# Last pair of a causal attention kernel: quantised values as two one-sided parts that TensorE adds while it turns them, the last block in two halves, and GpSimd adding the last two units

## The chip, the cores and the metric

One core of one Trainium2 chip runs the whole kernel. The metric is the time of one execution on the device in microseconds (us). The core has TensorE (PE: matrix products; its weight loads are listed as PEld), VectorE (DVE), ScalarE (ACT), GpSimd (POOL) and SyncE (SP, which here only issues DMAs). Each engine works through its own list of instructions in order, and the engines wait for one another through semaphores.

## The reference

x is 2048 rows of 128 numbers. The shapes of the arrays are Wq, Wk, Wv [128, 1024], Wo [1024, 128], 16 heads of 64.

```python
def _layernorm(x): return (x - mean(x)) / sqrt(var(x) + 1e-5)

def attn(x, Wq, Wk, Wv, Wo, bo):
    q, k, v = (x @ W, split into 16 heads of 64)
    logits = q @ k.T / 8 + causal mask
    return softmax(logits) @ v (heads joined) @ Wo + bo

def ffn(x, ternary_weight, bias, act_scale):
    scale = jnp.maximum(act_scale, 1e-05)
    x_int = jnp.clip(jnp.round(x / scale), -127, 127)
    x_dq = jnp.nan_to_num(x_int * scale, nan=0.0, posinf=10000.0, neginf=-10000.0)
    w = ternary_weight.astype(jnp.float32) - 1.0
    return x_dq @ w.T + bias

x = x + attn(_layernorm(x), Wq, Wk, Wv, Wo, bo)
x = x + ffn(_layernorm(x), ternary_weight, bias, act_scale)
```

## The kernel before

The 16 heads are worked as 8 pairs (heads A and B). The 2048 query rows are 4 blocks of 512 columns (four tiles of 128). A unit (b, j) is query block b against key tile j, for both heads. There are 40 units in a pair: 4, 8, 12 and 16 for blocks 0 to 3. For each unit TensorE makes the scores (lines 765 and 768, written transposed into `st`), ScalarE takes the exponential into `probs` (line 938, a ring of 5 buffers), GpSimd zeroes the triangle of a unit on the diagonal (`affine_select`, line 1356), and TensorE multiplies with v into `o_ps` (line 786). The softmax's sums are gathered by adding the `probs` of a block's units into `acc`: head A by GpSimd (line 1381), head B by VectorE (line 1110) in blocks 2 and 3. The exponential of unit u waits until unit u-5 has been added, since it takes that buffer. A product of `acc` with ones gives the sums over the partitions.

The order is written out by hand. One loop of steps s per pair drives all engines: step s belongs to unit u = s. On TensorE an odd step holds the scores of its unit, an even one the scores of its unit and then the values (line 786) of the two units before. Tables hang further work on steps: `LAST_EVENTS`, `LAST_ROOTS`, `LAST_WORK` and `LAST_HELP` (lines 104 to 122) do so for the last pair, in which the second half of the reference runs behind the attention, block by block. For block b it goes so: attention is added to x (`out`), VectorE takes mean and variance (`measure`: lines 1128, 1133), ScalarE the root (line 911, which needs a table load where an exponential came before), VectorE inverts it (`invert`: lines 1145 to 1150, 1175), ScalarE (and, in block 3, VectorE too, for two of four tiles) normalises (lines 918, 400), VectorE divides by the scale and rounds by adding a large number (line 1191), and then clips (`clip`, lines 1205 to 1211). For NaN to become 0, `clip` writes only where a value equals itself: a buffer is cleared to zero first (line 1183), ScalarE makes an unclipped copy (`probe`, line 927), VectorE compares it with itself (line 1210) and copies under that predicate (line 1211). TensorE turns the result (`qturn`, line 725: four 128x128 transposes into one bank), ScalarE copies it out (line 906), TensorE multiplies with the ternary weights (`prod`, line 730), VectorE adds x (line 1046), and a DMA stores the block (line 607). `add_bias` (line 1219) adds the second bias into x beforehand.

Block 3 cannot begin before the attention's last unit. There the sums are made per query row: `end_sums` (lines 800 and 807) takes `acc` up to key tile j = 13 and the last two units (j = 14, 15) straight from `probs`, by products with a column of ones: 14 products, that is 28 instructions, as each 32-bit product is issued twice. The `heads` event (line 669) multiplies `o_raw` with Wo, and VectorE scales and adds (line 1037) with the reciprocals of the sums (line 1031).

## Time and profile before

| | us |
|---|---|
| median of 3 runs | 876.07 |
| lowest, highest | 875.12, 878.71 |
| the profiled execution, its own time | 875.25 |
| its span in the profile | 873.5 |
| PE busy | 839.9 (96%) |
| DVE busy | 715.2 (82%) |
| POOL busy | 497.4 (57%) |
| ACT busy | 388.6 (44%) |

The span runs from the first to the last instruction of the profiled execution; 1.75 us of its time lie around it. Busy shares are means over the whole span. The last pair's work on which this change acts lies behind 800 us, so that the rows below are nearly all from there.

### The profile page before, as it was taken

How to read it: one execution, taken by the hardware profiler on the slowest of the kernel's cores; microseconds unless marked ns; L12 is line 12 of the kernel's file. 1: busy time of each engine (PE TensorE's matmuls, PEld its weight loads, DVE VectorE, ACT ScalarE, POOL GpSimd, SP SyncE). 2: the span in 40 equal slices, each digit the busy share in tenths (PEclk: the TensorE clock that was granted, in tenths of full speed). 3: DMA queues.
4: the chain of work that ended last, by engine and by line, in shares of the span. 5: the costliest groups of instructions: out<-in, count | busy, mean ns of one | idle time of the engine just before them, and what ended most of it. 6: DMA issues, size and time to landing. Idle time of an engine off the chain costs nothing.

```text
span 873.5 us, 13103 instructions
## 1 busy us (share of the span) xinstructions
PE 839.9 (96%) x3957; PEld 503.5 (58%) x3957; DVE 715.2 (82%) x1706; ACT 388.6 (44%) x568; POOL 497.4 (57%) x472
## 2 busy tenths in 40 slices
PE   4898999999999999999999999999999999999984
PEld 3555555666556555656665665656655565555544
DVE  6877989787886989778887789878887789868895
ACT  4544344445434434444443434444434444336662
POOL 5755547654566456665467546674466554765650
PEclk9999999999999999999999999999999999999995
DMA  3213351233304341243302342052212334020000
GB/s 88 49 26 79 75 156 33 58 84 76 70 14 102 92 113 38 53 102 73 74 13 68 85 102 89 13 129 63 68 29 60 90 73 121 23 64 1 13 12 25
DMA packets 40264, 56.71 MB, mean 65 GB/s; under 512 B 6913, under 2 KB 17153, under 8 KB 39681
## 3 DMA queue, kind: packets, MB, share of 16 engines
q1 hardware_dynamic: 40192, 55.86, 26.3%
...
q14 instruction: 40, 0.32, 0.1%
...
## 4 chain that ended last, share of the span: by engine, by line
PE 87%; DVE 5%; POOL 4%; issue 2%; ACT 1%; DMA 0%; POOLq 0%; DVEq 0%; ACTq 0%
PE o_ps L786 27%; PE max L749 17%; PE st L765 14%; PE st L768 14%; PE misc L714 3%; POOL acc L1381 3%; PE misc L691 3%; PE misc L642 2%; PE misc L644 2%; PE misc L643 2%; PE misc L655 1%; PE misc L657 1%; PE misc L656 1%; DVE part_max L1079 1%; POOL probs L1356 1%
## 5 line engine op out<-in xcount | busy, mean ns | idle before, releaser
L1381 POOL TENSOR_TENSOR acc<-acc,probs 128x512 f32<-128x512 f32 (+2 forms) x254 | 337.4, 1328 | 196.0 <-ACT probs L938 181.5
L938 ACT ACTIVATE probs<-st 128x1024 f32<-128x1024 f32 (+1 forms) x320 | 281.2, 896 | 363.2 <-PE st L768 359.1
L1079 DVE TENSOR_REDUCE part_max<-max 128x1 f32<-128x512 f32 x384 | 253.8, 682 | 48.1 <-PE max L749 45.6
L786 PE MATMUL o_ps<-probs,v 128*64 128x512 f32 (+3 forms) x1280 | 271.2, 542 | 3.5 <-POOL probs L1356 2.9
L1110 DVE TENSOR_TENSOR acc<-acc,probs 128x512 f32<-128x512 f32 (+2 forms) x190 | 165.7, 872 | 1.9 <-POOL probs L1356 0.9
L786 PEld LDWEIGHTS o_ps<-probs,v 128*64 128x64 f32 x1280 | 76.6, 136 | 130.3 <-issue 87.1
L1377 POOL TENSOR_TENSOR acc<-probs 128x512 f32<-128x512 f32 (+2 forms) x32 | 54.5, 1704 | 89.1 <-ACT probs L938 89.1
L1356 POOL TENSOR_SCALAR_AFFINE_SELECT probs<-probs 128x256 f32<-128x256 f32 x128 | 62.0, 484 | 51.7 <-ACT probs L938 51.6
L1084 DVE TENSOR_REDUCE part_max<-max 128x1 f32<-128x256 f32 (+1 forms) x188 | 76.6, 407 | 9.5 <-PE max L749 9.0
L1085 DVE CUSTOM_DVE_ANT_0 junk<-max,mask_qk 128x128 f32<-128x128 f32 x252 | 70.1, 278 | 4.6 <-PE max L749 4.5
L1006 DVE TENSOR_TENSOR stage<-misc,stage 128x512 fp32r<-128x512 f32 x56 | 38.6, 690 | 41.8 <-ACT stage L884 41.3
L765 PE MATMUL st<-qx_1a,kx_1a 128*128 128x512 f32 (+2 forms) x160 | 60.3, 377 | 0.0
L765 PE MATMUL st<-qx_0a,kx_0a 128*128 128x512 f32 (+2 forms) x160 | 59.1, 370 | 0.0
L765 PE MATMUL st<-qx_1b,kx_1b 128*128 128x512 f32 (+2 forms) x160 | 58.4, 365 | 0.0
L765 PE MATMUL st<-qx_0b,kx_0b 128*128 128x512 f32 (+2 forms) x160 | 58.3, 364 | 0.0
L749 PE MATMUL max<-kx_0a,qx_0a 128*128 128x512 f32 (+2 forms) x158 | 54.2, 419 | 3.5 <-DVE part_max L1079 2.7
L749 PE MATMUL max<-kx_1a,qx_1a 128*128 128x512 f32 (+2 forms) x160 | 54.0, 416 | 0.0
L749 PE MATMUL max<-kx_0b,qx_0b 128*128 128x512 f32 (+2 forms) x158 | 51.4, 401 | 0.7 <-DVE part_max L1079 0.3
L749 PE MATMUL max<-kx_1b,qx_1b 128*128 128x512 f32 (+2 forms) x160 | 51.0, 400 | 0.0
L749 PEld LDWEIGHTS max<-kx_1b,qx_1b 128*128 128x128 f32 x160 | 27.4, 188 | 28.0 <-issue 11.7
L749 PEld LDWEIGHTS max<-kx_0a,qx_0a 128*128 128x128 f32 x158 | 28.0, 193 | 25.7 <-issue 12.9
L1054 DVE STREAM_TRANSPOSE recip<-misc 128x512 f32<-128x512 f32 x31 | 22.2, 716 | 24.2 <-PE misc L692 24.2
...
## 6 DMA issues: line engine op xcount, KB each, us to landing
...
```

What stands on the lines that cost most here:

```text
L749: pe.matmul(to[:, 0:w], qx[pair.parity][h][:, BLOCK * b + P * r:BLOCK * b + P * (r + 1)], kx[pair.parity][h][:, BLOCK * ch:BLOCK * ch + w] ...
L765: pe.matmul(to[:, c0:BLOCK], kx[pair.parity][h][:, keys], qx[pair.parity][h][:, BLOCK * b + c0:BLOCK * (b + 1)], start=True, stop=False, s ...
L768: mm = pe.matmul(to[:, c0:BLOCK], ky[pair.parity][h][:, keys], qy[b % 2][h][:, c0:BLOCK], start=False, stop=True, skip_group_check=True)
L786: mm = pe.matmul(o_ps[HEAD * h:HEAD * (h + 1), c0:BLOCK], v_sb[pair.parity][:, j, HEAD * h:HEAD * (h + 1)], probs[u % RING][:, h, c0:BLOCK ...
L938: act.activation(probs[u % RING][:, :, c0:BLOCK], st_ps[u % 2][:, :, c0:BLOCK], ACT.Exp, scale=SCALE).then_inc(probs_done, 1)
L1079: dve.tensor_reduce(part_max[:, b, row, ch:ch + 1], logits[:, :], AX.X, ALU.max).then_inc(max_taken, 1)
L1084: dve.tensor_reduce(part_max[:, b, row, b:b + 1], logits[:, 0:P * r], AX.X, ALU.max)
L1085: dve.tensor_tensor_reduce(out=junk[row % 2][:, :], in0=logits[:, P * r:P * (r + 1)], in1=mask_qk[:, :], scale=1.0, scalar=LOWEST, op0=ALU ...
L1110: dve.tensor_tensor(to[:, c0:BLOCK], to[:, c0:BLOCK], probs[u % RING][:, B, c0:BLOCK], ALU.add).then_inc(acc_shared, 1)
L1356: pool.affine_select(out=tile, in_=tile, compare_op=ALU.is_ge, fill=0.0, base=0, pattern=[[0, 2], [1, P]], channel_multiplier=-1).then_inc ...
L1377: pool.tensor_tensor(to[:, :, c0:BLOCK], probs[(u - 1) % RING][:, heads, c0:BLOCK], probs[u % RING][:, heads, c0:BLOCK], ALU.add).then_inc ...
L1381: pool.tensor_tensor(to[:, :, c0:BLOCK], to[:, :, c0:BLOCK], probs[u % RING][:, heads, c0:BLOCK], ALU.add).then_inc(acc_pool, 1)
```

## The change

It touches the last pair only, apart from two constants that are made at the start.

- `clip` makes three values in place of five: the rounded number times the scale (`unclipped`), its part above zero limited by `top` = min(127 x scale, 1e4), and its part below zero limited by `bottom` = -`top`. As a NaN gives 0 in neither or both limits, the zeroed buffer, the `probe` and the predicate go away. `qturn` multiplies each of the two parts with the identity, as ordinary products into the same bank, which adds them: 8 products in place of 4 transposes per block.
- In block 3, turning, copying out, product, adding and storing are each done in two halves of 256 columns, in two banks.
- VectorE stops adding at j = 13. GpSimd adds units j = 14 and 15 for both heads once the last triangle is zeroed, and `end_sums` multiplies `acc` alone (8 products), after the values of both last units.
- The table with the root function is loaded at step 41. The bias of block 2 moves from step 45 to behind the last `clip`. `round` 2 moves from step 37 to 38, and ScalarE's normalising of block 2 from step 36 to 37.

```diff
-    29: ("round", 1), 31: ("measure", 2), 32: ("clip", 1), 35: ("invert", 2), 37: ("round", 2), 39: ("clip", 2),
-    43: ("measure", 3), 45: ("bias", 2), 46: ("invert", 3), 47: ("round", 3), 48: ("clip", 3),
+    29: ("round", 1), 31: ("measure", 2), 32: ("clip", 1), 35: ("invert", 2), 38: ("round", 2), 39: ("clip", 2),
+    43: ("measure", 3), 46: ("invert", 3), 47: ("round", 3), 48: ("clip", 3),
 }
 LAST_HELP = {
-    20: ("normalise", 0), 23: ("probe", 0), 28: ("normalise", 1), 30: ("probe", 1), 36: ("normalise", 2),
-    38: ("probe", 2), 46: ("normalise", 3), 47: ("probe", 3),
+    20: ("normalise", 0), 28: ("normalise", 1), 37: ("normalise", 2), 41: ("root set", 3), 46: ("normalise", 3),
 }
 PER_PAIR = {"k": BLOCKS, "q": BLOCKS, "v": TILES // 4, "shift": BLOCKS, "sum": BLOCKS, "out": BLOCKS,
             "qturn": 0, "prod": 0, "xturn": 0, "sums": 0, "heads": 0}
...
-        unclipped, clipped, quant_even, quantT = (
+        unclipped, above_even, below_even, quantT = (
             v_sb[0].rearrange("p t c -> p (t c)")[:, BLOCK * n:BLOCK * (n + 1)] for n in range(4))
-        quant = [quant_even, w_raw.rearrange("p n c -> p (n c)")]
+        above = [above_even, w_raw.rearrange("p n c -> p (n c)")]
+        below = [below_even, yT[:, 0:BLOCK]]
 
         ACC_POOL = [PER_BLOCK * (b + 1) - 1 for b in range(BLOCKS)]
...
         def acc_ready_to(eng, pair, j):
 
-            wait(eng, acc_shared, shared_count(pair, BLOCKS - 1, j))
+            wait(eng, acc_shared, shared_count(pair, BLOCKS - 1, min(j, LAST_BY_VECTOR)))
             wait(eng, acc_pool, pair.count(ACC_POOL_PAIR, ACC_POOL0[BLOCKS - 1] + j))
 
         def wait_probs(eng, pair, u):
+
+        def last_banks(kind, arg):
+
+            if arg < BLOCKS - 1:
+                return [(last_bank(kind, arg), slice(0, BLOCK))]
+            second = {"qturn": st_ps[0][:, 0, :], "prod": st_ps[1][:, 0, :]}[kind]
+            return [(last_bank(kind, arg), slice(0, BLOCK // 2)), (second, slice(BLOCK // 2, BLOCK))]
...
-                        sp.wait_ge(drained["prod"], arg + 1)
-                        ts = slice(PER_BLOCK * arg, PER_BLOCK * (arg + 1))
-                        sp.dma_start(out_dram[:, ts, :], xn[:, ts, :]).then_inc(out_done, 16)
+                        for n, (_, at) in enumerate(last_banks(kind, arg)):
+                            sp.wait_ge(drained["prod"], arg + n + 1)
+                            ts = slice(PER_BLOCK * arg + at.start // P, PER_BLOCK * arg + at.stop // P)
+                            sp.dma_start(out_dram[:, ts, :], xn[:, ts, :]).then_inc(out_done, 16)
                     if kind in ("k", "q"):
                         place(kind, of, arg)
...
+                                      stop=False, skip_group_check=True)
+                    pe.wait_ge(quant_done, 2 * arg + 2)
+                    for to, at in last_banks(kind, arg):
+                        for c in range(at.start, at.stop, P):
+                            mm = pe.matmul(to[:, c:c + P], below[arg % 2][:, c:c + P], ident[:, :], start=False,
+                                           stop=True, skip_group_check=True)
+                        mm.then_inc(filled[kind], 1)
                 elif kind == "prod":
                     pe.wait_ge(twt_done, 1)
-                    for r in range(PER_BLOCK):
-                        mm = pe.matmul(last_bank(kind, arg)[:, P * r:P * (r + 1)], quantT[:, P * r:P * (r + 1)], twT[:, :],
-                                       start=True, stop=True, skip_group_check=True)
-                    mm.then_inc(filled[kind], 1)
+                    for n, (to, at) in enumerate(last_banks(kind, arg)):
+                        pe.wait_ge(drained["qturn"], arg + n + 1)
+                        for c in range(at.start, at.stop, P):
+                            mm = pe.matmul(to[:, c:c + P], quantT[:, c:c + P], twT[:, :], start=True, stop=True,
+                                           skip_group_check=True)
+                        mm.then_inc(filled[kind], 1)
 
             def wo_loads(pair):
                 return 16 * (pair.index // 2 + 1)
...
@@ -789,26 +803,17 @@
                                    skip_group_check=True)
                 mm.then_inc(values_done, 1)
 
-            def end_sums(pair, part):
-
-                first, b = UNIT0[BLOCKS - 1], BLOCKS - 1
-                if part == 0:
-                    acc_ready_to(pe, pair, LAST_ADDED)
-                    pe.wait_ge(probs_done, UNITS * PAIRS - 1)
-                    for r in range(PER_BLOCK):
-                        for h in (A, B):
-                            pe.matmul(st_ps[0][:, 0, PER_BLOCK * h + r:PER_BLOCK * h + r + 1],
-                                      acc[b % 2][:, h, P * r:P * (r + 1)], ones[:, 0:1], start=(r == 0 and h == A),
-                                      stop=False, skip_group_check=True)
-                j = LAST_ADDED + 1 + part
-                wait_probs(pe, pair, first + j)
-                for r in range(j - PER_BLOCK * b, PER_BLOCK):
+            def end_sums(pair):
+
+                b = BLOCKS - 1
+                pe.wait_ge(probs_done, UNITS * PAIRS - 1)
+                for r in range(PER_BLOCK):
+                    acc_ready_to(pe, pair, max(LAST_BY_VECTOR, PER_BLOCK * b + r))
                     for h in (A, B):
                         mm = pe.matmul(st_ps[0][:, 0, PER_BLOCK * h + r:PER_BLOCK * h + r + 1],
-                                       probs[(first + j) % RING][:, h, P * r:P * (r + 1)], ones[:, 0:1], start=False,
-                                       stop=(part == 1), skip_group_check=True)
-                if part == 1:
-                    mm.then_inc(filled["sums"], 1)
+                                       acc[b % 2][:, h, P * r:P * (r + 1)], ones[:, 0:1], start=True, stop=True,
+                                       skip_group_check=True)
+                mm.then_inc(filled["sums"], 1)
 
             pe.wait_ge(consts, 1)
             for n, e in enumerate(BEFORE):
...
                     act.mul(shift[arg % 2][:, :], misc[0:2 * PER_BLOCK, 0:P], -1.0).then_inc(drained["shift"], 1)
                 elif kind == "qturn":
-                    act.wait_ge(filled["qturn"], arg + 1)
                     wait(act, filled["prod"], arg or None)
-                    act.copy(quantT[:, :], last_bank(kind, arg)[:, :]).then_inc(drained["qturn"], 1)
+                    for n, (to, at) in enumerate(last_banks(kind, arg)):
+                        act.wait_ge(filled["qturn"], arg + n + 1)
+                        act.copy(quantT[:, at], to[:, at]).then_inc(drained["qturn"], 1)
 
             def take_root(ts, n):
 
...
-                        probe(b)
+                    elif work == "root set":
+                        act.activation(warm[:, :], eps[:, :], ACT.Sqrt)
                 for kind, of, arg in events_at(pair, s):
                     event(kind, of, arg)
 
...
-                    dve.wait_ge(filled["prod"], arg + 1)
-                    dve.tensor_tensor(xn[:, ts, :], last_bank(kind, arg).rearrange("p (t d) -> p t d", d=DIM), x_sb[:, ts, :],
-                                      ALU.add).then_inc(drained["prod"], 1)
+                    for n, (bank_of, at) in enumerate(last_banks(kind, arg)):
+                        part = slice(ts.start + at.start // P, ts.start + at.stop // P)
+                        dve.wait_ge(filled["prod"], arg + n + 1)
+                        dve.tensor_tensor(xn[:, part, :], bank_of[:, at].rearrange("p (t d) -> p t d", d=DIM),
+                                          x_sb[:, part, :], ALU.add).then_inc(drained["prod"], 1)
 
 
 
...
-
             def round_off(b):
                 ts = block_tiles(b)
                 own = [t for t in ts if t not in helped_tiles(b)]
...
@@ -1202,13 +1192,18 @@
             def clip(b):
                 ts = block_tiles(b)
                 xq = xn[:, ts.start:ts.stop, :].rearrange("p t d -> p (t d)")
-                link(dve.tensor_scalar(clipped[:, :], xq, ROUND, QB, ALU.subtract, ALU.min))
-                link(dve.tensor_scalar(clipped[:, :], clipped[:, :], -QB, scale_used[:, :], ALU.max, ALU.mult))
-                link(dve.tensor_scalar(clipped[:, :], clipped[:, :], 1e4, -1e4, ALU.min, ALU.max))
-                number = unclipped[:, :].bitcast(I32)
-                dve.wait_ge(probe_done, b + 1)
-                link(dve.tensor_tensor(number, unclipped[:, :], unclipped[:, :], ALU.is_equal))
-                dve.copy_predicated(quant[b % 2][:, :], number, clipped[:, :]).then_inc(quant_done, 1)
+                link(dve.tensor_scalar(unclipped[:, :], xq, ROUND, scale_used[:, :], ALU.subtract, ALU.mult))
+                if b >= 2:
+                    dve.wait_ge(filled["qturn"], b - 1)
+                else:
+                    dve.wait_ge(w_done, PAIRS)
+                dve.tensor_scalar(above[b % 2][:, :], unclipped[:, :], 0.0, top[:, :], ALU.max, ALU.min
+                                  ).then_inc(quant_done, 1)
+                dve.tensor_scalar(below[b % 2][:, :], unclipped[:, :], 0.0, bottom[:, :], ALU.min, ALU.max
+                                  ).then_inc(quant_done, 1)
+                dve.wait_ge(quant_done, 2 * b + 2)
+                if b == BLOCKS - 1:
+                    add_bias(BLOCKS - 2)
                 if b != BLOCKS - 2:
                     add_bias(b)
 
...
-            link(dve.tensor_scalar(unround[:, :], scale_used[:, :], -ROUND, None, ALU.mult))
+            link(dve.tensor_scalar(top[:, :], scale_used[:, :], QB, 1e4, ALU.mult, ALU.min))
+            link(dve.tensor_scalar(bottom[:, :], top[:, :], -1.0, None, ALU.mult))
...
@@ -1359,12 +1353,14 @@
             def add_up(pair, u):
 
                 b, j = UNIT[u]
-                if not added_up(pair, u):
+                if j == 0:
                     return
                 c0 = first_column(b, j)
                 n = ACC_POOL0[b] + j
                 wait_probs(pool, pair, u)
-                heads = slice(A, B) if is_shared(pair, b) else slice(A, B + 1)
+                heads = slice(A, B) if is_shared(pair, b) and not ends_all(pair, u) else slice(A, B + 1)
+                if ends_all(pair, u):
+                    wait(pool, acc_shared, shared_count(pair, b, LAST_BY_VECTOR))
                 to = acc[b % 2][:, heads, :]
                 if j == 1:
 
@@ -1408,7 +1404,12 @@
                 now, u = at_step(pair, s)
                 if now.exists:
                     mask_diagonal(now, u)
-                    add_up(now, u)
+                    if ends_all(now, u):
+                        if u == UNITS - 1:
+                            add_up(now, u - 1)
+                            add_up(now, u)
+                    else:
+                        add_up(now, u)
                 if u == SPLIT and (now + 2).exists:
                     split_weights(pool, now + 2)
 
```

TensorE's order from the last values of the attention on, before:

```order
L786 MATMUL o_ps<-probs,v 64x256 [waits diagonal_done]
L786 MATMUL o_ps<-probs,v 64x256
L800 MATMUL st<-ones,acc 128x1 [waits probs_done,acc_pool,acc_shared]
L800 MATMUL st<-ones,acc 128x1 x7
L807 MATMUL st<-ones,probs 128x1 [waits diagonal_done]
L807 MATMUL st<-ones,probs 128x1 x3
L786 MATMUL o_ps<-probs,v 64x128 [waits diagonal_done]
L786 MATMUL o_ps<-probs,v 64x128
L807 MATMUL st<-ones,probs 128x1 [waits diagonal_done]
L807 MATMUL st<-ones,probs 128x1
L669 MATMUL st<-wo,o_raw 128x128 [waits probs_done,o_copied]
```

The same place of TensorE now:

```order
L800 MATMUL o_ps<-probs,v 64x256 [waits diagonal_done]
L800 MATMUL o_ps<-probs,v 64x256
L800 MATMUL o_ps<-probs,v 64x128 [waits diagonal_done]
L800 MATMUL o_ps<-probs,v 64x128
L813 MATMUL st<-ones,acc 128x1 [waits acc_pool,acc_shared,probs_done]
L813 MATMUL st<-ones,acc 128x1
L813 MATMUL st<-ones,acc 128x1 [waits acc_pool,acc_shared]
L813 MATMUL st<-ones,acc 128x1
L813 MATMUL st<-ones,acc 128x1 [waits acc_pool,acc_shared]
L813 MATMUL st<-ones,acc 128x1
```

The values of the last unit now come before all the sums, and the sums of the last two query tiles wait for GpSimd's additions.

VectorE's order behind the last block's measuring, before (w_raw is the buffer of the clipped block, v that of the steps between):

```order
L1133 BN_AGGR mean_var<-stats 128x2 x3
L1183 MEMSET w_raw 128x512 [waits w_done,filled_qturn]
L1219 TENSOR_TENSOR x_sb<-x_sb,fbias_sb 128x512
L1145 RECIPROCAL inv<-root 128x4 [waits root_done,chain]
```

```order
L1205 TENSOR_SCALAR v<-xn 128x512 [waits round_done]
L1206 TENSOR_SCALAR v<-v,columns 128x512 [waits chain]
L1207 TENSOR_SCALAR v<-v 128x512 [waits chain]
L1210 TENSOR_TENSOR v<-v 128x512 [waits probe_done,chain]
L1211 COPY_PREDICATED w_raw<-v 128x512 [waits chain]
L1219 TENSOR_TENSOR x_sb<-x_sb,fbias_sb 128x512
```

The same stretch of VectorE now (yT is the buffer of the part below zero):

```order
L1133 BN_AGGR mean_var<-stats 128x2 x3
L1145 RECIPROCAL inv<-root 128x4 [waits root_done]
```

```order
L1195 TENSOR_SCALAR v<-xn,columns 128x512 [waits round_done]
L1200 TENSOR_SCALAR w_raw<-v,columns 128x512 [waits filled_qturn,chain]
L1202 TENSOR_SCALAR yT<-v,columns 128x512
L1214 TENSOR_TENSOR x_sb<-x_sb,fbias_sb 128x512 [waits quant_done]
L1214 TENSOR_TENSOR x_sb<-x_sb,fbias_sb 128x512 [waits chain]
```

Two instructions are gone from ahead of the reciprocal, and two from the last clip; both biases stand behind it.

## Rows read from the trace of the kernel before

**Rows 1.** The timeline around steps 35 to 38: start us, us, engine, line, operation [idle before].

```profile
836.82 1.70 DVE L1211 COPY_PREDICATED w_raw<-v 128x512 f32<-128x512 int32 x1
838.67 0.63 PE L725 MATMUL max<-ident,w_raw 128*128 128x128 f32 x4 [0.71 <-DVE w_raw L1211]
844.60 1.65 ACT L918 ACTIVATE xn<-x_sb,drift,inv 128x128 f32<-128x128 f32 x4 [3.32 <-DVE drift L1175]
847.51 0.87 PE L786 MATMUL o_ps<-probs,v 128*64 128x384 f32 x4 [2.13 <-POOL probs L1356]
```

**Rows 2.** The timeline, TensorE at full clock: transposes, and two events of eight instructions.

```profile
818.11 0.60 PE L725 MATMUL max<-ident,v 128*128 128x128 f32 x4
...
826.75 1.16 PE L700 MATMUL misc<-ident,yT 128*128 128x128 f32 x8
827.74 1.06 PE L707 MATMUL misc<-wo,o_norm 128*128 128x128 f32 x8
828.56 0.48 PE L765 MATMUL st<-qx_1a,kx_1a 128*128 128x512 f32 x1
```

**Rows 3.** The timeline of GpSimd: additions of 512 and of 256 columns, the last triangle.

```profile
841.86 1.27 POOL L1381 TENSOR_TENSOR acc<-acc,probs 128x512 f32<-128x512 f32 x1
810.61 0.73 POOL L1381 TENSOR_TENSOR acc<-acc,probs 128x256 f32<-128x256 f32 x1
849.53 0.41 POOL L1356 TENSOR_SCALAR_AFFINE_SELECT probs<-probs 128x256 f32<-128x256 f32 x1 [0.32 <-ACT probs L938]
```

**Rows 4.** The timeline of the sums and what follows them.

```profile
849.85 1.95 PE L800 MATMUL st<-ones,acc 128*128 128x1 f32 x16
...
853.99 0.21 DVE L1031 RECIPROCAL rec<-st 128x8 f32<-128x8 f32 x1 [1.81 <-PE st L807]
856.05 1.11 PE L725 MATMUL max<-ident,v 128*128 128x128 f32 x4
857.20 0.58 ACT L906 COPY v<-max 128x512 f32<-128x512 f32 x1 [3.50 <-PE max L725]
858.73 0.38 DVE L1133 BATCH_NORM_AGGREGATE mean_var<-stats 128x2 f32<-128x6 f32 x4
859.14 0.30 ACT L911 ACTIVATE root<-mean_var,columns 128x4 f32<-128x4 f32 x1
859.56 0.63 DVE L1219 TENSOR_TENSOR x_sb<-x_sb,fbias_sb 128x512 f32<-128x512 f32 x1
860.23 0.18 DVE L1145 RECIPROCAL inv<-root 128x4 f32<-128x4 f32 x1
```

**Rows 5.** The timeline of the last block from rounding to its end.

```profile
861.76 0.75 DVE L1191 TENSOR_SCALAR xn<-xn,columns 128x256 f32<-128x256 f32 x2
863.00 0.49 DVE L1206 TENSOR_SCALAR v<-v,columns 128x512 f32<-128x512 f32 x1
864.72 0.73 DVE L1211 COPY_PREDICATED w_raw<-v 128x512 f32<-128x512 int32 x1
865.59 1.08 PE L725 MATMUL max<-ident,w_raw 128*128 128x128 f32 x4 [5.50 <-DVE w_raw L1211]
867.55 2.05 PE L730 MATMUL max<-twT,v 128*128 128x128 f32 x8 [0.87 <-ACT v L906]
869.63 0.69 DVE L1046 TENSOR_TENSOR xn<-max,x_sb 128x512 f32<-128x512 f32 x1 [2.89 <-PE max L730]
```

**Rows 6.** TensorE by windows: us, busy (instructions), granted clock, DMA share, GB/s.

```profile
18.00:20.00 2.00, 1.86 (x5) 0.50 0.00 0
20.00:22.00 2.00, 2.00 (x10) 0.94 0.00 0
...
852.00:854.00 2.00, 2.00 (x17) 0.77 0.00 0
...
870.00:873.50 3.50, 0.00 (x0) 0.50 0.28 80
```

**Rows 7.** The stores of the blocks (line 607): what the DMA queues moved behind 865 us.

```profile
DMA to landing us min/median/max: 2.3/2.3/2.8
```

47 lines of the change are left out of this document (13 added, 34 removed).

## The prediction

> **What bounds the kernel now.** I read the timeline of the last pair first, then the waits in it, then the granted clock by windows. The median of the runs is 876.07 us. The profiled execution took 875.25 us, 0.82 less, of which 1.75 lie around its span of 873.5. I sum against 875.25 and add the 0.82 at the end. Since only the last pair changes, everything before about 800 us stays, and two stretches count.
>
> Up to about 849 us TensorE is the busiest engine, but not without gaps. It stood 0.71 us before turning block 1, until VectorE had written the clipped block, and 2.13 us before the values of unit 37, until GpSimd had zeroed their triangle [rows 1]. The second gap leads back to ScalarE, which stood 3.32 us in front of normalising block 2, with the exponential of unit 37 queued behind it, because VectorE was late with `drift` [rows 1]. VectorE was late partly through clipping block 1, whose last operation alone took 1.70 us [rows 1], where its twin in block 3 took 0.73 [rows 5].
>
> From there to the end nothing runs beside the chain that could hide work. It is: sums until 853.99, attention added and measured until 859.11 (858.73 + 0.38), the inverse at 860.23 [rows 4], rounding until 862.51, clip until 865.45, turning, copy, product (867.55 to 869.60), the last add until 870.32 [rows 5], a store with 2.3 us to landing [rows 7]. TensorE's clock is 2.4 GHz until 852 to 854 (granted 0.77 there) and stays at 1.2 (0.50) to the end [rows 6].
>
> **The change, part by part.**
>
> *Turning by products, blocks 0 and 1.* Four transposes take 0.60 us at 2.4 GHz; sixteen instructions take 1.81, from the start of the first eight at 826.75 to the next event at 828.56 [rows 2]. That adds 1.2 us of TensorE per block, 2.4 for both. Here the Trainium skill speaks against the change: in "TensorE: Matmul & The Clock Gate", section "Terms", the transpose mode is said to be 4 times faster for 32-bit data. The trace shows a factor of 3.0; by the rule each turning would cost 2.4 us and the two blocks 1.2 us more than I take.
>
> *What that eats.* Clip 1 loses the comparison and the predicated copy, so the 0.71 gap goes. VectorE gains some 3 us there (1.70 for the copy, about as much for the comparison, which I estimate by it), so `drift` 2 is no longer late. The exponential of unit 37 also stands ahead of normalising block 2 now, so the 2.13 gap goes too. TensorE reaches the values of unit 37 at 847.51 - 0.71 - 2.13 + 2.4 = 847.07, 0.4 earlier. The normalising (1.65) now delays unit 38 instead. The last triangle ended at 849.94 [rows 3]; bounds for this are 1.0 earlier (all of VectorE's gain passed on) and 2.4 later (no gap closes). I take 0.6 earlier: 849.3.
>
> *The sums.* Before: 28 one-column instructions, sixteen of them 1.95 us [rows 4], ending just before 853.99. Now only the last four (0.5 us) stand behind GpSimd's last addition, while the others run beside it. The additions hold 2 x 256 and 2 x 128 columns: 1.27 and 0.73 by the rows for 512 and 256 [rows 3], 2.0 together. 849.3 + 2.0 + 0.5 + 0.05 of semaphores = 851.85: a gain of **2.1**. Bounds: 2.7 if the triangles come 0.6 sooner still; none if VectorE's clip 2 (three operations of 0.49 [rows 5]) gets in GpSimd's way for all its 1.5 us and the triangles come no sooner. The Trainium skill has such a rule: in "SBUF — State Buffer", section "Who interferes with whom", the two engines share a port pair, and the one that issues second waits out the whole instruction of the first. The 1.70 against 0.73 us agree with it; one such wait of 0.5 us is inside my range.
>
> *From the sums to the inverse* (6.24 us before: 853.99 to 860.23). The zeroing and the bias leave this place (the bias took 0.63 [rows 4]). The root now ends about 0.36 after the variance, which would give 859.47 in place of 860.23, 0.76 earlier. The table load moves ahead, but it only just ended in time before, so I cost it at nothing. A new obstacle appears: ScalarE copies block 2's turned tiles before the root. Turning it took 1.1 us for four transposes at 1.2 GHz; sixteen instructions take 3.6, as eight of `prod` take 2.05 with 0.27 of pipeline in it [rows 5]. At 1.2 GHz: heads 2.1 (853.99 to 856.05), turning 3.6 + 0.27, copy 0.62, root 0.33 = 6.9, a **loss of 0.7**. At 2.4 GHz heads and turning finish within VectorE's own way (5.1), a **gain of 1.1**.
>
> *From the inverse to the last add* (10.09 before: 860.23 to 870.32). Rounding until +2.28 stays. Then two passes of 0.49 and 0.05 between them stand ahead of the first product, not five operations and 2.94 us. The second limit runs beside the first eight products. Of sixteen turning instructions twelve stand ahead of the first half's copy, and the copy (0.38, estimated from half of 0.58 [rows 4] plus its fixed part) runs beside the last four. The product's first half runs on before the second copy has ended. The last add is a half: 0.38 for 0.69. At 1.2 GHz (0.22 us an instruction): 2.28 + 1.04 + 0.14 + 3.56 + 1.78 + 0.27 + 0.04 + 0.38 = 9.5, with a little for semaphores 9.6: a **gain of 0.5**. At 2.4 GHz (0.11): about 7.1, a **gain of 3.0**. The other bias and block 2's add stand behind the clip, beside the turning: 0.68 + 0.68 + 0.69 = 2.1 us against at least 3 us of turning, copy and product, so they cost nothing; without that cover block 2's add would hold up the bank of the last product.
>
> *The store.* Two DMAs of 128 KB, the first under way about 0.5 to 1 us earlier. How much of the 2.3 us goes with the size no row gives; between 0 and 1.15 (half) I take **0.4**.
>
> Sum at 1.2 GHz to the end: -2.1 + 0.7 - 0.5 - 0.4 = -2.3. Sum at 2.4 GHz to the end: -2.1 - 1.1 - 3.0 - 0.4 = -6.6.
>
> **Which clock.** The clock fell after the one-column products and their gaps. It came back early in the kernel, 0.50 in 18 to 20 us with TensorE busy for 1.86 of 2, then 0.94 in 20 to 22 [rows 6]. Before the change the tail never has such a stretch: turning block 2 ends 1.1 us after the heads, then TensorE waits. Now heads and turning are 5.7 us without a gap. I expect the clock to fall around the sums as before, to come back during or after the turning, and perhaps to fall again in the 3 us that TensorE waits for the last clip. I therefore take 1.7 of the 4.3 us between the two sums: **-4.0 us**, so 871.25 for the profiled execution and 872.1 us for the median.
>
> **The rivals.**
>
> *1.2 GHz to the end.* For it: granted 0.50 from 854 on, with TensorE busy 2.05 us at a stretch and no recovery [rows 5, 6]. Against it: the longer stretch now. 876.07 - 2.3 = 873.8.
>
> *2.4 GHz almost throughout.* For it: fewer one-column products (16 for 28) and shorter gaps ahead of the heads. Against it: the 2 us in which TensorE waits for GpSimd. 876.07 - 6.6 = 869.5.
>
> *TensorE is the bound ahead of the sums, and the turning is added to it: slower.* It decides if the 2.13 us gap stays, because what ends it (exponential, triangle) moves with TensorE. Then the last triangle comes 2.4 later, at 852.3; additions 2.0 and products 0.55 give 854.9, 0.9 later than before; with +0.7, -0.5 and -0.4 at 1.2 GHz the sum is +0.7: 876.8. For it: TensorE is busy nearly throughout between its two gaps. Against it: both gaps have named causes on VectorE and ScalarE which the change takes away. The point from which it costs is a delay of the last triangle by more than 1.5 us.
>
> **How the numbers follow.** Forecast 0.45, with a range of its own from 870.4 to 873.6; 1.2 GHz throughout 0.22; 2.4 GHz throughout 0.21; the slower one 0.12. Half a per cent is 4.4 us, about what a measurement of this kernel can tell from no change: faster means below 871.7. The 2.4 GHz case lies there nearly whole (0.20), of the forecast a third (0.14), of the 1.2 GHz case little (0.02): 0.36. Slower by as much needs 880.5: half of the slower case with mishaps at its other terms, 0.06. Within it 0.58. The range from 868.8 to 876.9 leaves out a part of the 2.4 GHz case below and half of the slower one above.
>
> **What would show it.** In the new profile: no TensorE wait ahead of turning block 1, and under 0.7 us before the values of unit 37; the reciprocal of the sums at 851.9; the inverse some 0.4 us after the variance at 2.4 GHz and up to 1.8 at 1.2, where ScalarE's root waits for the copy of block 2; the last block's first product 1.2 us after rounding (3.1 before); 0.11 or 0.22 us per turning instruction. I am wrong if the reciprocal comes after 853, or if the granted clock in the last 12 us is one level throughout.

## The result and the profile after

The changed kernel took 871.59 us (median of 7 runs, 869.80 to 872.79). The kernel before, run in turn with it, took 877.32 us (7 runs, 875.12 to 880.07, the three shown ahead among them). The ratio is 0.9934, with a 95% interval from 0.991 to 0.9958. The profiled execution took 872.33 us with a span of 870.6, against 875.25 and 873.5.

The page of the changed kernel, busy time by engine and the granted clock in 40 slices:

```profile
PE   844.7 (97%) x3993; PEld 510.2 (59%) x3993; DVE 708.9 (81%) x1696; ACT 386.5 (44%) x566; POOL 498.6 (57%) x474
PEclk9999999999999999999999999999999999999997
```

TensorE does 4.8 us more than before, VectorE 6.3 us less. Little of either lies on the path, so the stages have to be read.

**A point to count from.** VectorE's last addition of block 2 (line 1110, 128 columns) stands just ahead of the first clip. It started at 811.92 us in the profile before and at 813.11 after. Executions of one and the same kernel differ as much: other profiles of the kernel before had it at 812.69 and 811.21, a second of the changed one at 811.64; and the 7.68 us up to it from the start of an earlier addition (804.24 before, 805.43 after) are the same in both. The difference is made near the start of the kernel: one and the same VectorE operation (line 1092) already starts at 106.54 us before and at 107.94 after. In seven of the fourteen profiles here TensorE's clock falls at about 70 us, where TensorE has gaps, and these come to the addition at 812.69 to 814.64; in the other seven it stays, and they come to it at 811.21 to 812.13. Both kernels have executions of either kind. The windows, before and then after (us, busy, granted clock, DMA share, GB/s):

```profile
68.00:72.00 4.00, 2.81 (x12) 1.00 0.00 0
```

```profile
68.00:72.00 4.00, 2.59 (x6) 0.63 0.00 0
```

So each stage is counted from the addition. "Reciprocal" is that of the sums, "inverse" the first of block 3 (line 1145), "end" the end of the last addition:

| us | addition to reciprocal | to inverse | to end | to end of span | all |
|---|---|---|---|---|---|
| before | 42.07 | 6.24 | 10.09 | 3.18 | 61.58 |
| before, second profile | 41.74 | 6.46 | 10.10 | 2.71 | 61.01 |
| before, third profile | 41.93 | 6.25 | 10.09 | 2.72 | 60.99 |
| changed | 40.22 | 5.56 | 9.46 | 2.25 | 57.49 |
| changed, second profile | 40.26 | 5.57 | 9.47 | 2.26 | 57.56 |
| e1, sums alone | 42.30 | 6.24 | 10.09 | 2.74 | 61.37 |
| e2, all but the sums | 41.15 | 6.79 | 8.57 | 2.35 | 58.86 |
| e3, one part transposed | 37.76 | 5.42 | 8.22 | 2.29 | 53.69 |
| e4, sums of 64 columns | 40.27 | 4.90 | 8.76 | 2.26 | 56.19 |
| e6, no halves | 40.23 | 5.56 | 8.17 | 2.75 | 56.71 |
| e7, kept busy | 40.28 | 4.91 | 7.59 | 2.29 | 55.07 |
| e8, summed on VectorE | 38.98 | 4.48 | 9.43 | 2.24 | 55.13 |
| e10, normalised one step earlier | 40.93 | 5.55 | 8.50 | 2.22 | 57.20 |
| e11, before, kept busy | 41.82 | 5.90 | 10.09 | 2.73 | 60.54 |

The same stage repeats within 0.1 us between the two profiles of the changed kernel, and within 0.5 us between the three of the kernel before. A stage also moves with the moment at which the clock falls: e10 has the changed kernel's code in its last block and took 8.50 us there, not 9.46. From the addition to the end of the span the change saves 61.58 - 57.49 = 4.1 us, and 3.5 against the other two profiles of the kernel before. The spans show 2.9, since this execution came to the addition 1.19 later.

The timeline of the changed kernel where it used to wait, start us, us, engine, line, operation and [idle before]; it answers to [rows 1]:

```profile
839.79 1.05 PE L731 MATMUL max<-ident,w_raw 128*128 128x128 f32 x8
844.28 1.27 POOL L1377 TENSOR_TENSOR acc<-acc,probs 128x512 f32<-128x512 f32 x1
844.45 1.11 DVE L1173 SCALAR_TENSOR_TENSOR drift<-mean_var,inv 128x4 f32<-128x4 f32 x1
846.73 1.84 PE L800 MATMUL o_ps<-probs,v 128*64 128x512 f32 x8
847.07 1.63 ACT L924 ACTIVATE xn<-x_sb,drift,inv 128x128 f32<-128x128 f32 x4
849.72 0.98 PE L800 MATMUL o_ps<-probs,v 128*64 128x256 f32 x8 [0.48 <-POOL probs L1350]
```

The reader is to see what is missing: no idle time before turning block 1, none before the values of units 36 and 37 (the eight instructions at 846.73), none before normalising. A wait of 0.48 is left at unit 38. `drift` takes 1.11 us, about until GpSimd's addition beside it is done (845.55); before the change it took 0.16.

The timeline from the sums to the inverse, in place of [rows 4]:

```profile
850.18 1.43 POOL L1377 TENSOR_TENSOR acc<-acc,probs 128x512 f32<-128x512 f32 x1
850.41 1.48 DVE L1202 TENSOR_SCALAR v<-v,columns 128x512 f32<-128x512 f32 x1
850.63 1.70 PE L813 MATMUL st<-ones,acc 128*128 128x1 f32 x12
...
851.78 0.72 POOL L1377 TENSOR_TENSOR acc<-acc,probs 128x256 f32<-128x256 f32 x1 [0.17 <-POOL acc L1377]
852.64 0.58 PE L813 MATMUL st<-ones,acc 128*128 128x1 f32 x4 [0.32 <-POOL acc L1377]
853.33 0.21 DVE L1029 RECIPROCAL rec<-st 128x8 f32<-128x8 f32 x1 [1.44 <-PE st L813]
854.55 2.08 PE L731 MATMUL max<-ident,v 128*128 128x128 f32 x8
856.42 1.57 PE L736 MATMUL max<-ident,v 128*128 128x128 f32 x8
857.49 0.38 DVE L1133 BATCH_NORM_AGGREGATE mean_var<-stats 128x2 f32<-128x6 f32 x4
858.08 0.58 ACT L912 COPY v<-max 128x512 f32<-128x512 f32 x1 [5.23 <-PE max L736]
858.56 0.30 ACT L917 ACTIVATE root<-mean_var,columns 128x4 f32<-128x4 f32 x1
858.89 0.18 DVE L1145 RECIPROCAL inv<-root 128x4 f32<-128x4 f32 x1 [1.02 <-ACT root L917]
```

Twelve one-column instructions run ahead of and beside GpSimd's second addition, four come behind it. Then turning block 2 takes 2.08 and 1.57 us for eight instructions each, where eight take 1.05 at full clock (839.79 above), and the root waits for the copy of what was turned: 1.02 us of idle time on VectorE.

The last block, in place of [rows 5]:

```profile
861.74 0.49 DVE L1200 TENSOR_SCALAR w_raw<-v,columns 128x512 f32<-128x512 f32 x1
862.37 1.20 PE L731 MATMUL max<-ident,w_raw 128*128 128x128 f32 x4 [2.43 <-DVE w_raw L1200]
862.65 1.42 DVE L1214 TENSOR_TENSOR x_sb<-x_sb,fbias_sb 128x512 f32<-128x512 f32 x2
...
864.10 0.69 DVE L1046 TENSOR_TENSOR xn<-max,x_sb 128x512 f32<-128x512 f32 x1
...
865.92 1.15 PE L744 MATMUL max<-twT,v 128*128 128x128 f32 x4
867.93 0.42 DVE L1046 TENSOR_TENSOR xn<-st,x_sb 128x256 f32<-128x256 f32 x1 [0.40 <-PE st L744]
```

TensorE by windows, columns as in [rows 6] (us, busy, granted clock, DMA share, GB/s):

```profile
852.00:854.00 2.00, 1.69 (x20) 1.00 0.00 0
854.00:856.00 2.00, 2.00 (x14) 0.52 0.03 8
856.00:858.00 2.00, 1.99 (x11) 0.63 0.02 4
858.00:860.00 2.00, 1.13 (x8) 1.00 0.01 4
860.00:862.00 2.00, 0.00 (x0) 0.72 0.00 0
862.00:864.00 2.00, 1.63 (x8) 0.50 0.00 0
```

The clock fell at 854, behind the sums; it was back (1.00) from 858, behind the unbroken heads and turning, and fell again while TensorE waited for the last clip. The turning of the last block ran at 1.2 GHz.

### The profile page after: what moved, and what is told of

The parts are those of the page before. It is cut to its first block, busy times and chain, and to the rows that moved or that the text cites. A ratio compares the mean times of both kernels' runs of the same rounds, so it can differ in the third digit from the quotient of the medians.

```text
span 870.6 us, 13166 instructions
## 1 busy us (share of the span) xinstructions
PE 844.7 (97%) x3993; PEld 510.2 (59%) x3993; DVE 708.9 (81%) x1696; ACT 386.5 (44%) x566; POOL 498.6 (57%) x474
## 2 busy tenths in 40 slices
DMA packets 40279, 56.71 MB, mean 65 GB/s; under 512 B 6928, under 2 KB 17168, under 8 KB 39696
## 3 DMA queue, kind: packets, MB, share of 16 engines
HBM read 4.33 MB, written 1.05 MB: 6 GB/s over the span
## 4 chain that ended last, share of the span: by engine, by line
PE 91%; DVE 3%; POOL 3%; issue 1%; ACT 1%; DMA 0%; POOLq 0%; DVEq 0%; ACTq 0%
PE o_ps L800 28%; PE max L763 17%; PE st L779 14%; PE st L782 14%; PE misc L719 3%; PE misc L696 3%; POOL acc L1377 2%; PE misc L649 2%; PE misc L650 2%; PE misc L651 2%; PE misc L662 1%; PE misc L664 1%; PE misc L663 1%; DVE part_max L1079 1%; PE max L731 1%
## 5 line engine op out<-in xcount | busy, mean ns | idle before, releaser
L1377 POOL TENSOR_TENSOR acc<-acc,probs 128x512 f32<-128x512 f32 (+5 forms) x256 | 340.0, 1328 | 197.6 <-ACT probs L936 183.1
```

Source lines behind the costliest of these rows:

```text
L1377: pool.tensor_tensor(to[:, :, c0:BLOCK], to[:, :, c0:BLOCK], probs[u % RING][:, heads, c0:BLOCK], ALU.add).then_inc(acc_pool, 1)
```

## The experiments

Kernels named together ran on one chip, in turn with the kernel before. A ratio is to that kernel there, with its 95% interval.

**First set: what each part is worth.** The kernel before had a median of 875.35 us on this chip.

*e1: the sums alone, in the kernel before.*

```diff
-                if not added_up(pair, u):
+                if j == 0:
                     return
...
-                    add_up(now, u)
+                    if ends_all(now, u):
+                        if u == UNITS - 1:
+                            add_up(now, u - 1)
+                            add_up(now, u)
+                    else:
+                        add_up(now, u)
```

(with `end_sums` and `acc_ready_to` as in the change)

> The kernel before with only the sums changed: GpSimd adds the last two units, eight one-column products after both last values. Theory (the forecast's steps add up): the reciprocal of the sums comes about 1.5 to 2 us sooner counted from the scores of unit 38, and since clip 1, the normalising of block 2 and the turning stay, the time is 1.5 to 2.5 us under that of the kernel before. Rival (the sums only win because the gap before unit 37 closes): here that gap of about 2 us stays, GpSimd's two additions of 2.0 us stand in a row, and the gain is under 0.5 us.

Measured: 875.08 us, ratio 0.9985 (0.997 to 1.0). Its timeline:

```profile
847.72 0.87 PE L786 MATMUL o_ps<-probs,v 128*64 128x384 f32 x4 [2.14 <-POOL probs L1347]
...
850.82 3.58 PE L799 MATMUL st<-ones,acc 128*128 128x1 f32 x16
851.71 0.73 POOL L1374 TENSOR_TENSOR acc<-acc,probs 128x256 f32<-128x256 f32 x1 [0.17 <-POOL acc L1374]
...
854.43 0.21 DVE L1022 RECIPROCAL rec<-st 128x8 f32<-128x8 f32 x1 [0.68 <-PE st L799]
```

and its clock: 

```profile
850.00:852.00 2.00, 2.00 (x12) 0.50 0.02 4
```

The gap of 2.14 stays, so what closes it is in the rest of the change, not in the sums. And the shorter sums bring nothing here: GpSimd was done at 852.44, but the clock had fallen to 1.2 GHz before the sixteen instructions, which took 3.58 us in place of the 2.28 (1.70 + 0.58) of the changed kernel. This profile has the lowest mean clock of e1's twelve executions (0.981, the others 0.983 to 0.988), so the median need not have the same cause.

One thing the median hides: none of the twelve took more than 875.81 us, while 11 of the 24 executions of the kernel before beside them took 876.6 to 880.1. The third set comes back to this.

*e2: all of the change but the sums* (the same hunks, taken back).

```diff
-                if j == 0:
+                if not added_up(pair, u):
                     return
...
-                    if ends_all(now, u):
-                        if u == UNITS - 1:
-                            add_up(now, u - 1)
-                            add_up(now, u)
-                    else:
-                        add_up(now, u)
+                    add_up(now, u)
```

> The changed kernel with the old way of the sums (28 one-column instructions, the last two units from probs directly). Theory: 1.5 to 2.5 us slower than the changed kernel, so about 3.5 us under the kernel before. Rival (the clock decides): with more one-column products the granted clock of TensorE falls sooner and stays low longer, and it is 3 to 5 us slower than the changed kernel.

Measured: 871.52 us, ratio 0.9954 (0.9936 to 0.9972). In its timeline:

```profile
850.79 0.95 POOL L1359 TENSOR_SCALAR_AFFINE_SELECT probs<-probs 128x256 f32<-128x256 f32 x2
...
855.79 0.21 DVE L1038 RECIPROCAL rec<-st 128x8 f32<-128x8 f32 x1 [3.38 <-PE st L821]
```

The last triangle ended at 851.74, 37.10 us behind the addition we count from; before it was 849.94 - 811.92 = 38.02 [rows 3], in the changed kernel also 37.10 (850.21). That is the net gain of everything but the sums ahead of them: 0.92. From there to the reciprocal it takes 4.05, exactly as before (853.99 - 849.94), against 3.12 in the changed kernel: the sums' gain is 0.93. The two make the 1.85 of the table. The second and third profiles of the kernel before have 38.05 and 38.02 up to the triangle, but 3.69 and 3.91 from there to the reciprocal, so the sums' gain is 0.6 to 0.9.

These gains are read from stages. The profiled execution took 875.20 us and is one of three of e2's twelve at 875.2 to 876.0; the other nine took 870.7 to 872.5. Its median lies only 0.2 us above that of e4, measured beside it (871.29), though the stages of the two profiles differ by 2.7 (58.86 and 56.19). That the sums are worth 0.6 to 0.9 us in most executions is therefore not shown.

*e3: one limited part, transposed.* It shows what the second part costs TensorE.

```diff
-                dve.tensor_scalar(above[b % 2][:, :], unclipped[:, :], 0.0, top[:, :], ALU.max, ALU.min
-                                  ).then_inc(quant_done, 1)
-                dve.tensor_scalar(below[b % 2][:, :], unclipped[:, :], 0.0, bottom[:, :], ALU.min, ALU.max
-                                  ).then_inc(quant_done, 1)
+                dve.tensor_scalar(above[b % 2][:, :], unclipped[:, :], top[:, :], bottom[:, :], ALU.min, ALU.max
+                                  ).then_inc(quant_done, 2)
...
+                            mm = pe.transpose(to[:, c:c + P], above[arg % 2][:, c:c + P], ident[:, :])
```

> The changed kernel with one value limited on both sides in one VectorE operation, and turned by four transposes per block as before; the rule that NaN becomes 0 is left out. Halves, sums and tables stay. Theory: TensorE is the bound ahead of the sums, so the two blocks turned there give back 2 x 1.2 us less a wait of some tenths; block 2's turning no longer holds up ScalarE's root at 1.2 GHz (0.7 us), and block 3's turning shrinks by 2 to 3 us at 1.2 GHz against 0.5 us for the second limit: 3 to 5 us faster than the changed kernel. Rival (the sixteen instructions bring TensorE's clock back): without them the tail stays at 1.2 GHz to the end, and the gain is under 2 us.

Measured: 868.77 us, ratio 0.991 (0.9884 to 0.9936). The reciprocal comes 2.5 us earlier than in the changed kernel (37.76 for 40.22): that is the price of the second part in blocks 0 and 1, which is turning by products on TensorE and one more limit of 0.48 us on VectorE. The last triangle ended 34.64 behind the addition (846.46 + 1.19 - 813.01), so that without the second part the change would gain 3.4 us there in place of 0.92. In the last block it saves 1.24 more, both at 1.2 GHz, and not more because of this:

```profile
861.12 0.69 DVE L1040 TENSOR_TENSOR xn<-max,x_sb 128x512 f32<-128x512 f32 x1
...
861.91 1.19 PE L738 MATMUL max<-twT,v 128*128 128x128 f32 x4 [1.05 <-DVE xn L1040]
```

The product's bank is free only when VectorE has added block 2, which stands behind two biases (1.42 us). With less turning, TensorE waits 1.05 us for it.

*e4: the sums by products of 64 columns.* Same arithmetic, but each product writes 64 equal columns.

```diff
-                        mm = pe.matmul(st_ps[0][:, 0, PER_BLOCK * h + r:PER_BLOCK * h + r + 1],
-                                       acc[b % 2][:, h, P * r:P * (r + 1)], ones[:, 0:1], start=True, stop=True,
+                        c = HEAD * (PER_BLOCK * h + r)
+                        mm = pe.matmul(st_ps[0][:, 0, c:c + HEAD],
+                                       acc[b % 2][:, h, P * r:P * (r + 1)], ones[:, :], start=True, stop=True,
                                        skip_group_check=True)
```

> The changed kernel with the sums' products made against 64 columns of ones in place of one; VectorE takes the reciprocal of every 64th. The instruction takes its 0.12 us for the weight load either way. Theory A (what TensorE does during the sums lets its clock fall): the granted clock stays at 2.4 GHz through heads and turning of block 2, in most executions, and the time falls by 1 to 3 us. Theory B (the waits of TensorE around 849 to 853 let it fall, whatever the products): no change within 0.5 us.

Measured: 871.29 us, ratio 0.9942 (0.992 to 0.9963). The timeline, then the clock by windows:

```profile
850.23 1.75 PE L814 MATMUL st<-ones,acc 128*128 128x64 f32 x12
...
854.00 1.16 PE L731 MATMUL max<-ident,v 128*128 128x128 f32 x8
```

```profile
854.00:856.00 2.00, 2.00 (x17) 1.00 0.00 0
...
860.00:862.00 2.00, 0.64 (x3) 0.85 0.00 0
862.00:864.00 2.00, 2.00 (x11) 0.50 0.00 0
```

The first twelve instructions cost 1.75 for 1.70 us, and the clock stayed at 2.4 GHz through the heads and the turning of block 2. All four profiles with 64-column sums (e4, e7, e8, e11) have 1.00 from the sums to the end of the heads and of block 2's turning; in all ten with one-column sums it falls just ahead of the sums (e1), in them, or within about 2 us behind them. The inverse comes 0.66 sooner (4.90 for 5.56). In the last block it fell again, while TensorE waited 3.36 us for the clip.

**Second set: halves and clock.** The kernel before had a median of 879.09 us on this chip.

*e5: the changed kernel again*, the measure for the others.

> The changed kernel itself once more, beside the other kernels of this call. Both theories: its ratio to the kernel before lies in the interval measured first (0.991 to 0.9958). The granted clocks of its executions and of the kernel before's are to be seen beside their times: if the clock makes the spread, the executions of the kernel before at the lowest mean clock are its slowest.

Measured: 871.42 us, ratio 0.9916 (0.9901 to 0.9932). The changed kernel's median is what it was (871.59), the one before is 1.8 higher than in the first comparison and 3.7 higher than on the chip of the first set. This difference is what the third set is about.

*e6: no halves.*

```diff
-            if arg < BLOCKS - 1:
+            if arg < BLOCKS:
                 return [(last_bank(kind, arg), slice(0, BLOCK))]
```

> The changed kernel with the last block turned, copied, multiplied, added and stored in one piece. Theory: at 1.2 GHz the halves save the gap between turning and product (0.9 us, of which 0.1 stays), 0.3 us of the last add and 0.9 us of the store: about 2 us slower than the changed kernel. Rival (two DMAs and two more semaphores cost what the halves save): within 0.5 us of it.

Measured: 872.58 us, ratio 0.9925 (0.991 to 0.9939). The store: 2.75 us from the last addition to the end of the span, against 2.22 to 2.35 in all eight profiles with halves, so the halves give 0.5 there. Its last block ran at 2.4 GHz in the profile:

```profile
862.00:864.00 2.00, 1.35 (x12) 1.00 0.00 0
```

Its 8.17 us from inverse to end therefore stand against the 7.59 of e7, not the 9.46 of the changed kernel: 0.6 for the halves at that clock. The medians differ by 1.2 us with intervals that overlap.

*e7: TensorE kept busy.* e4, and idle products into an unused bank around the product of block 2.

```diff
+                    if arg == 2:
+                        spin(2)
                     pe.wait_ge(twt_done, 1)
...
+                    if arg == 2:
+                        spin(11)
+
+            def spin(n):
+
+                pe.wait_ge(drained["xturn"], 1)
+                for _ in range(n):
+                    pe.matmul(misc[:, :], kx[1][A][:, 0:P], qx[1][A][:, 0:BLOCK], start=True, stop=True,
+                              skip_group_check=True)
```

> The changed kernel with the sums against 64 columns and 13 products of 512 columns into an unused bank, 2 ahead of block 2's last product and 11 behind it, which nobody reads. They stand in TensorE's wait for the last clip (about 3.4 us). Theory (the last block runs at 1.2 GHz because TensorE waits there): the granted clock stays at 2.4 GHz to the end, twenty instructions on the path take 0.11 in place of 0.22 us, and it is 1.5 to 2.5 us faster than the changed kernel. Rival: the clock falls all the same, or the products delay the last turning: no gain, or up to 2 us slower.

Measured: 870.22 us (868.42 to 872.18), ratio 0.9897 (0.988 to 0.9914). The timeline of its last block; the granted clock is 1.00 in every window from 840 up to 866:

```profile
856.78 2.78 PE L756 MATMUL misc<-qx_1a,kx_1a 128*128 128x512 f32 x11
...
860.40 0.68 PE L731 MATMUL max<-ident,w_raw 128*128 128x128 f32 x4 [0.83 <-DVE w_raw L1212]
...
862.07 0.37 ACT L924 COPY v<-max 128x256 f32<-128x256 f32 x1 [3.24 <-PE max L736]
862.13 0.69 DVE L1058 TENSOR_TENSOR xn<-max,x_sb 128x512 f32<-128x512 f32 x1
...
862.92 0.68 PE L746 MATMUL max<-twT,v 128*128 128x128 f32 x4 [0.50 <-ACT v L924]
```

Four turning instructions take 0.68 us, not 1.20. The wait of 0.50 is put down to ScalarE, whose first copy was done at 862.44; what ended just ahead of 862.92 is VectorE's add of block 2 (862.82), as in e3.

*e8: the two parts added by VectorE* and only their sum transposed, with e7's edits (14 idle products in place of 11).

```diff
+                link(dve.tensor_scalar(above[b % 2][:, :], unclipped[:, :], 0.0, top[:, :], ALU.max, ALU.min))
+                link(dve.scalar_tensor_tensor(out=above[b % 2][:, :], in0=unclipped[:, :], scalar=0.0,
+                                              in1=above[b % 2][:, :], op0=ALU.min, op1=ALU.add))
+                dve.tensor_scalar(above[b % 2][:, :], above[b % 2][:, :], bottom[:, :], None, ALU.max
+                                  ).then_inc(quant_done, 2)
```

> As the run before (64 columns, products that nobody reads, here 2 and 14), but VectorE adds the two parts: four operations in place of three (part above, part below added to it, lower limit), NaN still becomes 0, and TensorE turns one part by four transposes. Theory (turning by products costs more than it saves): VectorE pays 1.2 us more per block, TensorE saves 1.2 us per block at 2.4 GHz ahead of the sums and the last block pays 1.2 against 1.3 us, so it is 2 to 3 us faster than the run before it. Rival (VectorE becomes the bound around clip 1, where its operations take up to 1.7 us): slower than the run before it.

Measured: 870.80 us (868.55 to 872.20), ratio 0.9899 (0.9882 to 0.9917). It gains 1.24 of e3's 2.5 ahead of the sums, and has the shortest way to the inverse (4.48), but its last block ran at 1.2 GHz again (clock 0.78 in 858 to 860, then 0.50), behind a wait of 3.18 us for the longer clip.

By their ratios e7 and e8 are the fastest versions measured that compute the whole reference. They lie 1.2 and 0.6 us below the changed kernel on the same chip, with intervals that overlap its own.

**Third set: the kernel before, and where the gap closes.** Its median on this chip was 878.28 us.

*e9: the kernel before again.*

> The kernel before itself, for its executions' times beside their granted clocks and one more profile. Theory (the clock makes its spread of 874 to 881 us): the slow executions have a mean clock of 0.979 to 0.981, and in the profile of one of them TensorE's clock falls 3 us or more before 853 us or once more elsewhere, with every instruction up to there as long as in the first profile. Rival (something else, as transfers, makes the spread): the same fall at 853, and the time is lost elsewhere.

Measured: 879.00 us (875.63 to 880.12), ratio 1.0008 (0.999 to 1.0026). Each execution has its mean granted clock beside it. Nine of ten lay at 877.8 to 880.1 us with a clock of 0.979 to 0.981, the profiled one at 875.63 with 0.987. The 23 runs of the kernel before beside it split in the same way: 877.6 to 880.4, most of them at 0.979 to 0.981, and 874.6 to 875.9 at 0.982 to 0.989. The changed kernel, in its 13 runs, had no clock below 0.988 and nothing over 873.67 us. On the chip of the first set the kernel before had a middle group too: thirteen executions at 874.3 to 875.5, six at 876.6 to 877.0, and five at 878.6 to 880.1, these last at 0.979 to 0.981. The mean clock alone does not fix the time: e1's profiled execution had 0.981 and took 875.38.

*e10: block 2 normalised at step 36, as before.*

```diff
-    20: ("normalise", 0), 28: ("normalise", 1), 37: ("normalise", 2), 41: ("root set", 3), 46: ("normalise", 3),
+    20: ("normalise", 0), 28: ("normalise", 1), 36: ("normalise", 2), 41: ("root set", 3), 46: ("normalise", 3),
```

(and rounding at 37 in place of 38)

> The changed kernel with ScalarE's normalising of block 2 back at step 36 and VectorE's rounding of it at step 37. Theory (the order of these two steps and VectorE's shorter clip 1 each close a part of the gap of 2.1 us before the values of unit 37): ScalarE waits for drift until about 0.8 us before the scores of unit 37 are there, the exponential comes about 0.9 us later, TensorE waits about 0.9 us in place of 0, and the time is within 1 us of the changed kernel. Rival (the moved step alone closed the gap): the gap of 2 us is back and it is 1.5 to 2 us slower.

Measured: 872.53 us, ratio 0.993 (0.9907 to 0.9953).

```profile
846.10 1.66 ACT L924 ACTIVATE xn<-x_sb,drift,inv 128x128 f32<-128x128 f32 x4 [1.88 <-DVE drift L1173]
...
848.98 0.87 PE L800 MATMUL o_ps<-probs,v 128*64 128x384 f32 x4 [0.67 <-POOL probs L1350]
```

ScalarE waits 1.88 us for `drift`, not 3.32 [rows 1], and TensorE 0.67, not 2.13. That does not mean that `drift` comes 1.4 sooner. The line for it, in the kernel before and then here:

```profile
844.40 0.16 DVE L1175 SCALAR_TENSOR_TENSOR drift<-mean_var,inv 128x4 f32<-128x4 f32 x1
```

```profile
844.96 1.11 DVE L1173 SCALAR_TENSOR_TENSOR drift<-mean_var,inv 128x4 f32<-128x4 f32 x1
```

Counted from the addition it ends at 32.47 us here (846.07 - 813.60) and at 32.64 in the kernel before, only 0.2 sooner. The waits are shorter because they begin later: TensorE, with more turning to do, comes to the values of unit 37 at 34.71 in place of 33.46, and begins them at 35.38 in place of 35.59. The last triangle ended at 37.81 behind the addition, against 38.02 before and 37.10 in the changed kernel. So of the 0.92 ahead of the sums 0.2 is what is left of the shorter clip when the turning is paid, and 0.7 comes from the moved step: the reciprocal is 0.7 later (40.93). Neither theory had this: the moved step does most of what is left, but not all of it.

*e11: the kernel before, kept busy.* Its sums made by products of 64 columns, and eight idle products where it waits 2.13 us.

```diff
+                            if of.is_last and v == UNITS - 3:
+                                spin(8)
                             values(of, v)
```

> The kernel before with two additions that change nothing it stores: eight products of 512 columns into an unused bank, which nobody reads, in the gap of 2.1 us before the values of unit 37, and the sums made against 64 columns of ones in place of one. Theory (this gap and the one-column products let the clock fall, and when it falls makes the spread of the times): the mean clock rises to 0.988 or more, the heads and the last block run at 2.4 GHz at least in part, the slow executions of 877 us and more go away, and the median falls by 2 to 5 us against the kernel before. Rival (the clock is a symptom): it stays at 875 to 879 with the same spread.

Measured: 874.74 us (12 runs, 873.93 to 877.07), ratio 0.9969 (0.9952 to 0.9986). The idle products fill the gap, without lengthening the stage to the reciprocal (41.82):

```profile
845.13 2.14 PE L738 MATMUL misc<-qx_1a,kx_1a 128*128 128x512 f32 x8
```

No clock is below 0.986 and no run above 877.1. The kernel loses its executions of 878 to 880 us, and 3.5 us of its median, though little was taken off the path that the profiles show (60.54 us in the table against 61.0). As both edits only give TensorE more to do, this speaks for TensorE's clock as what makes these executions.

*e12: the kernel before a third time*, for a profile of such an execution.

> The kernel before a third time, for the profile of one of its slow executions. Theory (in those the clock has fallen in or right behind the gap before the values of unit 37, and stays low): granted 0.50 from about 847 to 850 us on, the one-column products take 0.22 us each in place of 0.12, and the reciprocal of the sums comes about 3 us later, counted from VectorE's last addition of block 2, than the 42 us of the two profiles so far. Rival: the clock falls at 853 to 855 as in those, and the time is lost behind it or ahead of the last pair. If the profiled execution has a mean clock of 0.984 or more it says nothing on this, and the place stays open.

Measured: 874.51 us (4 runs, one of them 878.59 at 0.979), ratio 0.9983 (0.9929 to 1.0036). The profiled execution was one of the others (clock 0.985), so the place where the clock falls in the executions at 0.979 stays open. Open too is which of e11's two edits prevents it. e11 acts only in the last pair and has none of them, which puts their cause there. e1 has none either, though on its chip only five of 24 executions of the kernel before were above 878 us. It fills no gap and keeps one-column sums, only fewer of them (16 instructions for 28), so it points to the sums.

## Why the prediction was right or wrong

The forecast was 872.1 us; 871.59 came. The nearness is partly luck: it was 876.07 less 4.0, and what was measured is 877.32 less 5.7. More weight stood on "within 0.5%" than on "faster by over 0.5%", and it came out faster by 0.66%.

**The step that failed for the total is the base.** The prediction took the median of three runs as what its sum is to be subtracted from. The executions of the kernel before spread from 874.3 to 880.8 us, with an upper group of 877.6 and more, and how many belong to it differs by chip (medians 875.35, 878.28, 879.09). The changed kernel has no such executions, and no step asked what the change does to executions that the profile does not show. Against the profiled execution the sum came close: -4.0 forecast, -4.1 measured from the common point, or -3.5 if the other two profiles of the kernel before are the measure. Its terms were less exact than their sum.

**Turning by products:** forecast 1.2 us per block of TensorE, 2.4 for both; e3 gives 2.5. The Trainium skill's factor of 4 ("TensorE: Matmul & The Clock Gate", "Terms") would have made this 3.6, as an estimate; the runs go with the trace's 3.0.

**What that eats:** both gaps closed, as forecast, but the step from VectorE's gain to a `drift` that is "no longer late" failed. Clipping block 1 with its bias took 4.14 us (834.64 to 838.78), before 6.52 (832.61 to 839.13), 2.4 less where about 3 was expected. It began 0.8 later behind the addition, as VectorE waits for a TensorE that has more turning to do, and so ended 1.5 sooner. Up to `drift` 1.3 of this were lost again, of which 0.95 is its last operation, stretched from 0.16 to 1.11 beside GpSimd's addition; it was ready 32.45 behind the addition in place of 32.64. What closed the gap before unit 37 is TensorE coming later and the exponential standing ahead of the normalising; the second was forecast, and by e10 it is worth 0.7. The last triangle came 0.9 sooner and 0.6 was taken, so this term was sized too small.

**The sums:** the additions and products were to save 1.5 us more, they saved 0.93 (0.6 and 0.8 against the other profiles of the kernel before). The term was too large by 0.57 or more: GpSimd's first addition took 1.43 and not 1.27 beside VectorE's limit, 0.17 passed between its two additions, and the rest are hand-overs (850.21 to 853.33 is 3.12 for the 2.55 of the working). VectorE paid more: its second limit took 1.48 us, not 0.48, which nothing waited for. By the Trainium skill ("SBUF — State Buffer", "Who interferes with whom") the engine that issues second on the shared port waits out the other's instruction; this stretched limit agrees, with 1.0 us in one wait. The two misses nearly cancel: -1.85 for -2.1. The reciprocal stood at 853.33, and by the prediction's own sign (wrong if it comes after 853) that was a miss. Counted from the addition it is some 0.3 later than forecast, and the second profile has it at 851.90: the place at which an execution comes to the addition differs by more than the sign allowed for.

**Sums to inverse:** 6.9 at 1.2 GHz and 5.1 at 2.4 were forecast. e2, whose clock was at 1.2 from 856 on, just behind its reciprocal, shows 6.79; e4 and e7 at 2.4 show 4.90. The changed kernel lies between them with 5.56, by the clock of 0.52 and 0.63 in the windows above. The new obstacle is there as described: the root waits for the copy. The inverse comes 1.02 behind the variance's end (857.87), between the 0.4 and 1.8 of the two clocks.

**Inverse to end:** 9.6 forecast at 1.2 GHz, 9.46 measured. At 2.4 the forecast was 7.1 and e7 shows 7.59. The working had named the cause without pricing it: block 2's add, covered by 3 us of turning, copy and product at 1.2 GHz, is not covered at 2.4, and the product waits some 0.5 us. The last block's first product comes 1.2 us after rounding (862.37 behind 861.18), as said.

**The store:** 0.4 forecast, 0.5 by e6 and 0.9 between the two first profiles, as the one before had 3.18 where its kin have 2.7.

**The clock:** it fell behind the sums, came back behind the turning and fell again before the last clip, all three as forecast. The two stages together gave -1.3, against -1.5 (0.2 at 1.2 GHz less 1.7).

**The rivals.** 1.2 GHz to the end and 2.4 GHz throughout are both refuted as descriptions of these profiles (0.52, then 1.00, then 0.50); e7 comes near the second with a kernel made for it. TensorE as the bound, and slower, is refuted by its time: the last triangle was 0.9 sooner, not 2.4 later. Its mechanism was half right, though. With the gaps closed TensorE is the bound from 830 to 848 us (busy 18.00 of 18 us, 15.16 before), and the turning is added to it: at 2.5 us before the sums, turning by products is the largest thing that the change gives back, and e3 and e8 show it.
